# Moving loads, clears and a bias between the stages of a quantised attention, with shorter lags behind it

## The diff under test

Seven value slots instead of two are filled in the score stage: two as before, four in the memory of the first layer's expert weights, one at the end of xnT. The new ones are cleared, and the projection bias is added to h, by GpSimd in the projection stage. Only the eighth pair is loaded in the weighting stage, into the slot of the first, and W1 is loaded behind it. All of W2 is loaded at the start of the gate stage, from SyncE's queue. The roots and reciprocals of the last layer norm go tile by tile, and the lags behind them are four steps shorter. Two activations that spread queries or probabilities become one. The row of counts is formed in the score stage. Among the experts ACT weights a tile's result at the end of the step in which it comes, not in the next one.

```diff
-        EARLY_W2 = (W13 + W2) // (FC * E)
...
+        SLOT16 = 2 * 2 * IPT * EH // 2
+        places16 = [vbd[:, n, :, :, :].rearrange("p g b k -> p (g b k)") for n in range(2)] + [
+            weights[0:EH, n * SLOT16:(n + 1) * SLOT16] for n in range((W13 + W2) // SLOT16)] + [
+            xnT[0:EH, 2 * T - SLOT16:2 * T]]
+        PLACES = len(places16)
...
 # projections, gpsimd
+                for place16 in places16[2:]:
+                    nc.gpsimd.memset(place16, 0.0)
+                for t in range(NT):
+                    nc.gpsimd.tensor_tensor(h[:, t, :], h[:, t, :], bproj[:, :], ALU.add)
                 pool.wait_ge(am4, 1)
...
 # projections, scalar
-                load_w2(act, range(EARLY_W2))
...
 # scores, sync
-                for n in range(2):
-                    sp.wait_ge(v_stored16[n], 64)
+                for n in range(PLACES):
+                    sp.wait_ge(v_stored16[n % 2], 64 * (n // 2 + 1))
                     load_v16(sp, n)
...
 # scores, tensor and scalar
+                nc.tensor.matmul(bank[7][:, 0:P], ones16[:, :], upper16[:, :], start=True, stop=True).then_inc(counted, 1)
...
-                    for w, dest in enumerate(spread16(n)):
-                        nc.scalar.activation(dest, images[:, :, w, :], ACT.Identity, bias=rounding[0:EH, 1:2])\
-                            .then_inc(q5, 1)
+                    nc.scalar.activation(spread16(n), images, ACT.Identity, bias=rounding[0:EH, 1:2]).then_inc(q5, 1)
...
+                act.wait_ge(counted, 1)
+                nc.scalar.activation(iota16[:, :], bank[7][:, 0:P], ACT.Copy)
...
 # weighting, sync
-                for n in range(2, PAIRS):
-                    sp.wait_ge(v_zero, n - 1)
+                for n in range(PLACES, PAIRS):
+                    sp.wait_ge(o_ps6, n - PLACES + 1)
                     load_v16(sp, n)
+                for e in range(NE1):
+                    sp.dma_start(w1_all[0:EH, e, :, :].rearrange("p c f -> p (c f)"), a["L1_ffn_W1"][e, :, :])\
+                        .then_inc(w1_loaded, 16)
+                sp.dma_start(w1_all[EH:EH + 1, :, 1, :], a["L1_ffn_b1"]).then_inc(w1_loaded, 16)
...
 # weighting, gpsimd and scalar
-                for n in range(2, PAIRS):
-                    nc.gpsimd.memset(places16[n], 0.0).then_inc(v_zero, 1)
-                for t in range(NT):
-                    nc.gpsimd.tensor_tensor(h[:, t, :], h[:, t, :], bproj[:, :], ALU.add).then_inc(h_biased, 1)
...
-                    for w, dest in enumerate(spread16(n)):
-                        nc.scalar.activation(dest, images[:, :, w, :], ACT.Copy).then_inc(pt6, 1)
+                    nc.scalar.activation(spread16(n), images, ACT.Copy).then_inc(pt6, 1)
...
 # gate stage, vector
                 def norm(t):
-                    if t % GROUP == 0:
-                        dve.wait_ge(sdev7, t // GROUP + 1)
-                        nc.vector.reciprocal(sdevs[:, 1, t:t + GROUP], sdevs[:, 0, t:t + GROUP]).then_inc(inv7, 1)
-                        dve.wait_ge(inv7, t // GROUP + 1)
+                    dve.wait_ge(sdev7, t + 1)
+                    nc.vector.reciprocal(sdevs[:, 1, t:t + 1], sdevs[:, 0, t:t + 1]).then_inc(inv7, 1)
+                    dve.wait_ge(inv7, t + 1)
...
-                unrolled(NT, [(keep_gate, 12), (order, 12), (norm, 9), (residual, 3), (lower, 0)])
+                unrolled(NT, [(keep_gate, 8), (order, 8), (norm, 5), (residual, 3), (lower, 0)])
...
 # gate stage, tensor
-                nc.tensor.matmul(bank[6][:, 0:P], ones16[:, :], upper16[:, :], start=True, stop=True).then_inc(counted, 1)
-                unrolled(NT, [(gate, 11), (turn_x, 10), (project, 3), (turn_o, 1)])
+                unrolled(NT, [(gate, 7), (turn_x, 6), (project, 3), (turn_o, 1)])
...
 # gate stage, scalar
-                load_w2(act, range(EARLY_W2, NE1))
...
-                    tiles = slice(t + 1 - GROUP, t + 1)
-                    nc.scalar.activation(sdevs[:, 0, tiles], meanvars[:, tiles, 1], ACT.Sqrt, bias=eps[:, 0:1])\
+                    nc.scalar.activation(sdevs[:, 0, t:t + 1], meanvars[:, t, 1:2], ACT.Sqrt, bias=eps[:, 0:1])\
...
-                unrolled(NT, [(copy_x, 10), (deviation, 4), (keep_ot, 1), (lift, 0)])
+                unrolled(NT, [(copy_x, 6), (deviation, 4), (keep_ot, 1), (lift, 0)])
...
 # experts, scalar
-                unrolled(SLOT_TILES, [(keep, 3), (weigh, 5), (relu, 2), (copy_hot, 1)])
+                unrolled(SLOT_TILES, [(keep, 3), (relu, 2), (copy_hot, 1), (weigh, 4)])
...
 # gate stage, sync
-                for e in range(NE1):
-                    sp.dma_start(w1_all[0:EH, e, :, :].rearrange("p c f -> p (c f)"), a["L1_ffn_W1"][e, :, :])\
-                        .then_inc(w1_loaded, 16)
-                sp.dma_start(w1_all[EH:EH + 1, :, 1, :], a["L1_ffn_b1"]).then_inc(w1_loaded, 16)
-
+                load_w2(sp, range(NE1))
```

More of the change, by code:

```diff
@@ L1104, in tower @@
         rq = sdevs[:, 0, :]
+        SLOT16 = 2 * 2 * IPT * EH // 2
[3 more added lines that the diff above has]
+        PLACES = len(places16)
+        v_slots16 = [place.bitcast(BF16).rearrange("p (b k) -> p b k", k=EH) for place in places16]
         kmask16 = pkbd[:, :, :, :].rearrange("p g m r -> p (g m r)")[:, 0:HG * S // 2].bitcast(BF16)\
@@ L1208, in tower @@
         k_ready = [sem(f"k_ready{u}") for u in range(2)]
+        counted = sem("counted")
         v_stored16 = [sem(f"v_stored16_{u}") for u in range(2)]
-        v_zero = sem("v_zero")
         v_ready16 = [sem(f"v_ready16_{n}") for n in range(PAIRS)]
@@ L1227, in spread16 @@
         def spread16(n):
[L1229 to L1235, removed]
+            groups = apart16[:, n % 2, :].rearrange("p (x w r) -> p x w r", w=4, r=S)
+            return groups[:, :, 0:4:3, :]
         def load_v16(sp, n):
             for m in range(HG):
-                sp.dma_start(v_slots16[n][m * S:(m + 1) * S, :, m * D:(m + 1) * D], on_diagonal(v_scr16, n, m))\
+                sp.dma_start(v_slots16[n % PLACES][m * S:(m + 1) * S, :, m * D:(m + 1) * D], on_diagonal(v_scr16, n, m))\
                     .then_inc(v_ready16[n], 16)
@@ L1316, in _ @@
             def _(pe):
+                nc.tensor.matmul(bank[7][:, 0:P], ones16[:, :], upper16[:, :], start=True, stop=True).then_inc(counted, 1)
                 for n in range(PAIRS):
-                    pe.wait_ge(q5, 2 * n + 2)
+                    pe.wait_ge(q5, n + 1)
                     pe.wait_ge(k_ready[n % 2], 2 * (n // 2 + 1))
@@ L1357, in _ @@
                 unrolled(PAIRS, [(exponent, 3), (keys, 0), (queries, 0)])
-        pr6, pi6, tr6, pt6, o_ps6, o_sb6, st6, am6, par6, sc6, h_biased = (sem(n) for n in (
-            "pr6", "pi6", "tr6", "pt6", "o_ps6", "o_sb6", "st6", "am6", "par6", "sc6", "h_biased"))
+                act.wait_ge(counted, 1)
+                nc.scalar.activation(iota16[:, :], bank[7][:, 0:P], ACT.Copy)
+        pr6, pi6, tr6, pt6, o_ps6, o_sb6, st6, am6, par6, sc6 = (sem(n) for n in (
+            "pr6", "pi6", "tr6", "pt6", "o_ps6", "o_sb6", "st6", "am6", "par6", "sc6"))
         o_all = xnT[:, 0:NT * E].rearrange("p (n e) -> p n e", n=NT)
@@ L1411, in turn @@
                     pe.wait_ge(pi6, n + 1)
-                    wait(pe, pt6, 2 * n - 2)
+                    wait(pe, pt6, n - 1)
                     for g in range(2):
@@ L1421, in attend @@
                     pe.wait_ge(v_ready16[n], 16 * HG)
-                    pe.wait_ge(pt6, 2 * n + 2)
+                    pe.wait_ge(pt6, n + 1)
                     wait(pe, o_sb6, n - 1)
@@ L1430, in attend @@
                                                           own16(n)[:, g, k, c, w, :],
-                                                          v_slots16[n][:, (2 * g + k) * IPT + 2 * c + w, :], start=(w == 0),
+                                                          v_slots16[n % PLACES][:, (2 * g + k) * IPT + 2 * c + w, :], start=(w == 0),
                                                           stop=(w == 1), skip_group_check=True)
@@ L1457, in tower @@
         ot16 = ot[:, :, :, :].rearrange("p u g t -> p u (g t)").bitcast(BF16)
-        counted, iota_kept, r8, chosen8, prefix8, low8, exp8, comb8, columns, on_lines, table8, tile_known, table_known = (
-            sem(n) for n in ("counted", "iota_kept", "r8", "chosen8", "prefix8", "low8", "exp8", "comb8", "columns",
+        r8, chosen8, prefix8, low8, exp8, comb8, columns, on_lines, table8, tile_known, table_known = (
+            sem(n) for n in ("r8", "chosen8", "prefix8", "low8", "exp8", "comb8", "columns",
                              "on_lines", "table8", "tile_known", "table_known"))
@@ L1578, in _ @@
                     .then_inc(columns, 1)
-                dve.wait_ge(iota_kept, 1)
                 for c in range(2 * NT // CHUNK):
@@ L1662, in gate @@
                     wait(pe, g_kept7, t - 1)
-                    if t == 0:
-                        pe.wait_ge(iota_kept, 1)
                     for c in range(2):
@@ L1763, in deviation @@
```

(9 more changed lines are left out.)

## What the kernel has to compute

```python
def fake_quant(x):                      # one scale per tensor
    scale = max(abs(x).max() / 127, 1e-8)
    return clip(round(x / scale), -128, 127) * scale

x = layernorm(h)
q, k, v = split(fake_quant(x) @ fake_quant(w_qkv) + b_qkv)
attn = fake_quant(softmax(fake_quant(q) @ fake_quant(k).T * hd ** -0.5))
out = attn @ fake_quant(v)
h = h + fake_quant(out) @ fake_quant(w_proj) + b_proj

x = layernorm(h)
topw, topi = top_k(x @ Wr, 2);  topw = softmax(topw)
combine = zeros(T, 8).at[token, topi].add(topw)
y = einsum(relu(x @ W1[e] + b1[e]) @ W2[e]) + b2[e]
h = h + einsum(combine, y)
```

## Baseline

| what | value |
|---|---|
| median of three runs | 816.93 us |
| profiled execution | 818.06 us, span 816.4 us |
| granted TensorE clock, mean | 0.83 |
| busy: PE / DVE / ACT / POOL | 80% / 48% / 31% / 22% |
| projections of the quantised attention | 403.6 to 442.3 us of the span |
| scores | 442.3 to 482.6 us |
| weighting of the values | 482.6 to 514.5 us |
| output projection, norm and gate | 514.5 to 563.7 us |
| slot tables, then 39 expert tiles | 563.7 to 799.3 us |
| last scatters and store of the output | 799.3 to 816.4 us |

### One profiled run, no edit

How to read it: one execution, slowest core, us unless ns; L and a number is a source line. 1 busy time by engine, 2 the same in 40 slices (tenths; PEclk the granted TensorE clock), 3 DMA queues, 4 the chain that set the end, 5 groups by cost and what they waited for, 6 DMA issues and landing times. The chain is left out here.

```text
span 816.4 us, 13712 instructions
## 1 busy us (share of the span) xinstructions
PE 651.1 (80%) x4550; PEld 483.9 (59%) x4550; DVE 392.4 (48%) x973; ACT 255.5 (31%) x578; POOL 180.5 (22%) x193
## 2 busy tenths in 40 slices
PE   6699997959988999999374223484599999999991
PEld 6689996947744555555232112263377777777770
DVE  0256662259655664746558983576422222222220
ACT  0133333227520111111187923431023333333330
POOL 3012211030030000000002555000325444544432
PEclk9799997559969999999755555555599999999997
DMA  9732222153001000000120214783112222222213
GB/s 284 138 102 85 86 58 30 68 99 50 2 0 30 0 1 2 0 1 0 59 87 9 34 15 24 199 237 91 36 20 36 36 41 41 35 36 41 40 20 92
DMA packets 84032, 46.24 MB, mean 57 GB/s; under 512 B 59389, under 2 KB 77582, under 8 KB 83942
## 3 DMA queue, kind: packets, MB, share of 16 engines
q1 hardware_dynamic: 69426, 28.24, 15.0%
q0 software_dynamic: 10048, 10.23, 7.7%
q10 hardware_dynamic: 4500, 7.00, 2.9%
HBM read 34.24 MB, written 12.75 MB: 58 GB/s over the span
## 5 line engine op out<-in xcount | busy, mean ns | idle before, releaser
L1712 PE MATMUL bank<-qks,big 96*128 (+1 forms) x312 | 110.1, 495 | 0.9 <-ACT big L1788 0.6
L1829 POOL DMA_INDIRECT sums_of<-xn,token_i x39 | 61.7, 1583 | 116.5 <-ACT xn L1806 113.8
L1735 PE MATMUL bank<-weights,big 128*128 x468 | 82.6, 326 | 0.8 <-ACT big L1799 0.8
L1016 DVE SCALAR_TENSOR_TENSOR h<-bank,comb,h 128x192 f32<-128x192 f32 x144 | 50.2, 410 | 59.1 <-PE bank L932 59.1
L1712 PEld LDWEIGHTS bank<-qks,big 96*128 96x128 f32 (+1 forms) x312 | 57.1, 193 | 34.0 <-issue 3.4
L1735 PEld LDWEIGHTS bank<-weights,big 128*128 128x128 f32 x468 | 75.1, 190 | 1.3 <-issue 1.0
L919 PE MATMUL bank<-xnT,weights 128*128 128x512 f32 x144 | 70.4, 612 | 0.5 <-PEq L621 0.5
L932 PEld LDWEIGHTS bank<-weights,qks 128*128 128x128 f32 x288 | 46.7, 192 | 30.5 <-issue 16.3
L1607 DVE TENSOR_SCALAR big<-bank 128x384 f32<-128x384 f32 x39 | 21.8, 558 | 87.8 <-PE bank L1712 87.8
L960 ACT ACTIVATE qks<-bank 128x512 f32<-128x512 f32 x36 | 21.5, 598 | 133.9 <-PE bank L923 130.2
L932 PE MATMUL bank<-weights,qks 128*128 128x192 f32 x288 | 57.5, 343 | 4.2 <-DVE qks L1007 3.5
(11 more groups left out here) (284 smaller groups left out, 1141.7 us busy)
## 6 DMA issues: line engine op xcount, KB each, us to landing
xload<-in_x SPq DMA_DIRECT2D x16, 384.0 KB, 3.1
weights<-in_L_ffn_W ACTq DMA_DIRECT2D x8, 576.0 KB, 6.9
qks<-in_L_ffn_W SPq DMA_DIRECT2D x8, 576.0 KB
big<-in_L_tok_proj_weight SPq DMA_DIRECT2D x4, 576.0 KB, 8.1
v_scratch<-vt POOLq DMA_DIRECT2D x32, 48.0 KB, 2.1
pos_scratch<-big SPq DMA_DIRECT2D x8, 192.0 KB, 1.9
xload<-pos_scratch SPq DMA_DIRECT2D x8, 192.0 KB, 2.6
sums_of<-h SPq DMA_DIRECT2D x4, 384.0 KB, 8.0
```

The source lines that it names most:

```text
L1016: nc.vector.scalar_tensor_tensor(tile, bank[6 + k // 2][:, (k % 2) * E:(k % 2 + 1) * E], comb[:, ds(blk * TPB + k, 1), e:e + 1].rearrange( ...
L1712: mm = nc.tensor.matmul(bank[half][:, 0:FH], xsT[0:rows, u, c, :], w1_all[0:rows, ds(expert, 1), c, half * FH:(half + 1) * FH] .rearrange( ...
L1735: mm = nc.tensor.matmul(bank[6 + u][:, 0:E], hiddenT[:, u, c * P:(c + 1) * P], w2_all[:, ds(expert, 1), c, :].rearrange("p a n -> p (a n)" ...
L1829: pool.indirect_dma_start(out=sums_of, out_offset=bass.IndirectOffsetOnAxis(ap=token_i[:, t:t + 1], axis=0), in_=xn[:, t % 2, :], in_offse ...
```

## A guess before measuring

Bound by short chains across engines with TensorE half idle, and at the very end by serial scatter DMAs. Terms 0 + 1 + 10.5 + 4 + 4.2, given as about 19.5 us less: 797.5 us, range 790 to 806.

## On the chip

The edit saved 1.7% of the run time.

The changed kernel takes 803.38 us (median of four runs, 802.68 to 804.11) beside 816.80 us for the kernel before (median of four runs here, 815.78 to 819.45): a ratio of 0.9831, 95% interval 0.9806 to 0.9856, 13.4 us less. The time lies inside the predicted range of 790 to 806 us, but 5.9 us above the likeliest value: 13.4 us gained where 19.5 were forecast (the terms of the forecast add up to 19.7).

What follows compares the result with a forecast made beforehand.

Steps and rivals of the forecast that it cites:

- Weighting stage: Weighting of the values: early value loads, a faster first rounding and an earlier last reduction, together about 10.5 us less.
- value loads made a stage earlier: Weighting stage: TensorE no longer waits for value loads, all eight pairs run at 2.2 us; about 5.5 us less.
- a faster first rounding: Weighting stage: DVE's first rounding, 1.03 us while GpSimd cleared against 0.36 otherwise, gets 0.6 us shorter.
- a last reduction that no longer waits behind GpSimd's bias additions: Weighting stage: GpSimd's reduction began at 513.14, its peak ready at 508.9; about 4.3 us go with the additions moved.
- Projections: Projection stage: ACT's 2.68 us of W2 issue go, slowed roundings give 2 to 3 us back over some nine tiles; net about zero.
- Scores: Score stage: one activation for two saves perhaps 1 us.
- Gate stage: Projection and gate: 1.34 us of ACT issue go, gate transposition starts earlier, DVE steps fuller; 4 us less in all.
- the first transposition for the gate four steps of 1.2 us sooner: Gate stage: the first transposition, at 527.55 before, can come four steps of about 1.2 us earlier.
- The slowdown of 1 us per tile by tile-by-tile roots: Gate stage, risk: per-tile roots make each of sixteen steps wait 1 us more; part of the slower case, chance 0.02.
- The end: Kernel's end: weighting one step sooner starts the series of scatters, 4.26 us apart, one scatter sooner; 4.2 us less.
- The rival by which the time would have been about 824 us: Gate steps 1 us longer each, GpSimd's work costing 6 us in projections, 14.7 us gained: about 824 us; slower, chance 0.02.

## Afterwards

### Why the prediction was right in its direction and 6 us too hopeful

The kernel went from 816.8 to 803.4 us; 797.5 was forecast. The main cause of the gain is the weighting stage, from 31.9 to 25.4 us, and behind it the gate stage (3.3 us) and the end (3.2 us).

- **Weighting stage, forecast 10.5 us less, measured 6.5: the step that failed.** The forecast added up 5.5 us for value loads made a stage earlier, 0.6 for a faster first rounding and 4.3 for a last reduction that no longer waits behind GpSimd's bias additions. These gains came. Moving the bias additions alone out of the stage took 4.5 us off it (31.9 to 27.5): GpSimd's own chain of clears, 6.9 us of idle, additions and 5.8 us of idle had held the last reduction until 513.14 us, 4.3 us after its peak. The early value loads, with the small changes beside them, are worth the other 6.0 us by difference; they were not run alone. What the sum left out was a price for W1, which the change loads behind the last value load. Its transfers fill the DMA engines from about 490 us of the span on (share 1.01 to 1.03 in each stretch of 4 us from 492 to 508), and TensorE, in the middle of 32 small products with no wait among them, stood for 3.79 us. With W1 loaded in the gate stage again and all else as changed, the stage took 21.5 us instead of 25.5 (read from DVE's first instruction in both), the run was unbroken, and the gate stage stayed at 45.8 us; so the forecast 10.5 us (31.9 to 21.5) were there, and W1's place gave 4.0 of them back. That W1's transfers cost this is shown; that TensorE stood because its next instructions came late by DMA is inferred from one packet of an instruction queue that goes by TensorE's program: it moved 12 us after the start of the stage with W1 elsewhere, and 17 us after it, during the halt, with W1 there; counted in TensorE's products, at 3136 to 3143 in the three kernels without W1 in the stage, and at 3209, where TensorE stood, in the three with it. The gate stage took 45.8 us with the DMA engines full (share 1.01) as with a share of 0.63.

- **Projections, forecast about zero, measured +0.1 us.** The 2.68 us of DMA issue that ACT lost were paid back by GpSimd's clears, as forecast, but over three tiles and not nine: roundings of 0.71, 1.36 and 1.36 us instead of 0.26, of which the last two ended 0.1 us behind the end of a clear. So the size came right partly by luck: fewer roundings were held, each for longer. Three other runs with the same code in this stage took 39.0 to 39.2 us, so the +0.1 is uncertain by some 0.4. The sixteen additions behind the clears slowed the roundings hardly at all (0.26 to 0.29 us). In the kernel before with the bias alone moved, which has no clears in this stage, the first roundings took 0.26 us and those beside the additions 0.27 to 0.32. Why a clear held a rounding and an addition, at 0.56 us of GpSimd each, did not, no run shows.

- **Scores, forecast 1 us less, measured 0.2.** One activation of 0.72 us took the place of two of 0.91 together, but DVE is the engine that sets this stage: busy for 34.3 of 40.1 us, and TensorE waits for its block-diagonal keys (24.0 us of idle ahead of the products of the scores). ACT's gain was mostly off the path.

- **Gate stage, forecast 4 us less, measured 3.3.** The parts were sized nearly right. With the old lags and roots alone put back, the stage took 47.6 us instead of 45.8: 1.8 us are the shorter lags, the other 1.5 us what ACT no longer does at the start. The forecast had the first transposition for the gate four steps of 1.2 us sooner; the lags brought it 3.5 us sooner, and the tiles behind it, with fuller DVE steps, took 1.7 us longer. The slowdown of 1 us per tile by tile-by-tile roots, which the forecast named as a risk, did not come.

- **The end, forecast 4.2 us less, measured 3.2.** With the old order of ACT's weighting put back the end took 17.0 us instead of 13.7. The forecast had the series of scatters start one whole scatter of 4.26 us sooner; the last tile but two was weighted 3.6 us sooner against the last result (6.3 us ahead of it instead of 2.7), and its scatter then started 4.3 us after the one before it, at the pace of the series. The series is still bound by its pace: the last scatter starts 2.9 us after ACT began to weight its rows.

- **Forecast in the other direction.** The rival by which the time would have been about 824 us needed 1 us more in every gate step and 6 us in the projections; the projections moved by 0.1 us and the gate stage got shorter.

### What to carry to other kernels

W1, eight loads of 576 KB put into a stage where nothing waits for it, was not free for that: the stage took 25.46 us with it and 21.49 without. What gave it away in the trace was 3.79 us of idle put down to "issue" inside a run of 32 equal products, in all three kernels with W1 there and in none of the three without, and a packet of the instruction queue q8, which started at product 3209 instead of 3136 to 3143. That TensorE stood for that packet is the author's inference from these places. In another kernel, look for both. When several engines' chains end within a few microseconds of each other, as value loads and GpSimd's additions did here, price every chain to the stage's end; removing one shows only the distance to the next.

### What the runs showed that was not expected

- TensorE lost 3.79 us within a run of 32 small products while W1 filled the DMA engines (share 1.01 to 1.03 in each stretch of 4 us from 492 to 508); with the load elsewhere the same run had no gap.
- GpSimd stood for 5.8 to 7.1 us between kinds of work in three places: 6.89 and 7.12 us between the clears and the additions, 5.82 us between the additions and the reduction over partitions. With the additions taken out of the stage the reduction followed its peak at once, but it had waited 17.05 us for it, so whether such a gap lies between clears and reduction cannot be seen. What the idle is spent on, no run here shows. Where it falls ahead of a longer wait it can't be told from that wait: in the projections of the changed kernel the reduction came 14.5 us after the additions and followed its peak within 0.2 us.
- In the changed kernel W1 moved at about 225 GB/s (225 to 227 in the stretches of 4 us from 496 to 508) and W2 at about 410 GB/s (411 to 412 from 512 to 520), both with the DMA engines full (share 1.02 to 1.03). The matrices are equally large, 576 KB each, W1 over 96 partitions and W2 over 128. What makes the difference was not tried.
